# TensorE's turn with fewer changes between plain and rounded work, and the values projected into a score bank

### What does this kernel compute?

```python
xn = layernorm(x)                                   # 8 x 1024 x 256
# attention: 16 heads of 16, each query sees itself and the 63 keys before it
q, k, v = (xn @ w + b, split into heads)            # q and k are RMS-normalised per head
scores = q k^T / 4, masked to the window
attn = softmax(scores + log(fitness))               # fitness is one factor per row, it cancels in the softmax
a = (attn @ v) @ wo + bo
# experts: top 2 of 8, the 16384 (token, choice) rows sorted by expert and cut into 8 equal chunks
h = gelu(chunk @ W1[e])                             # 256 -> 1024
eo = h @ W2[e]                                      # 1024 -> 256, added back with the routing weight
return x + a + ffn
```

### Which lines change?

TensorE's order in a turn is changed: both transposes of the exponentials stand together behind the first hidden quarter; the second and third quarters run without transposes between them; the transposes of the sums, the product with the values, and the transposes of x and of q and k follow as one stretch; then the fourth quarter, the values' projection and the output projection. The values' projection writes the score bank S[:, 2] instead of M. It waits for `at_ready` (the attention's product has been read from that bank), the scores wait for `v_ready` (the values have been read from it), and the projection of q and k waits for `acc_done` (the residual has been read from M). The orders of ScalarE and VectorE are changed with it: the sums are kept after the second GELU, the third GELU comes before the high part of the attention; the values and the low part of x are made before the residual, and the third low part of the hidden layer after it.

```diff
--- before.py
+++ after.py
@@ -593,17 +593,18 @@
                 exponentials(i)
                 if ahead:
                     gelu(i + 1, 0)
-                keep_l(i)
-                if ahead:
                     gelu(i + 1, 1)
                 if last:
                     act.wait_ge(s["y_ps"], i + 1)
                     weights_hi(e + 1, 2)
+                keep_l(i)
+                if ahead:
+                    gelu(i + 1, 2)
+                attention_hi(i)
+                if last:
                     weights_hi(e + 1, 3)
-                attention_hi(i)
                 if ahead >= 1:
                     move_halo(i + 1)
-                    gelu(i + 1, 2)
                     keep_q(i + 1)
                 if ahead >= 2:
                     x_hi(i + 2)
@@ -741,8 +742,8 @@
                 else:
                     dve.wait_ge(s["halo_moved"], t)
                 dve.wait_ge(s["v_ps"], t + 1)
-                V.tensor_tensor(v0[WIN:P, :], M[0:WIN, 0:D], bv_b[0:WIN, :], ALU.add)
-                V.tensor_tensor(v1[:, :], M[:, 0:D], bv_b, ALU.add).then_inc(s["v_ready"], 1)
+                V.tensor_tensor(v0[WIN:P, :], S[0:WIN, 2, 0:D], bv_b[0:WIN, :], ALU.add)
+                V.tensor_tensor(v1[:, :], S[:, 2, 0:D], bv_b, ALU.add).then_inc(s["v_ready"], 1)
 
             def rows_lo(t):
                 dve.wait_ge(s["gTh_ready"], t + 1)
@@ -906,15 +907,16 @@
                     split(i + 1, 0)
                 attention_rows(i)
                 if ahead >= 1:
+                    keep_k(i + 1)
+                attention_lo(i)
+                if ahead >= 1:
                     split(i + 1, 1)
-                attention_lo(i)
-                residual(i)
-                if ahead >= 1:
-                    keep_k(i + 1)
-                    split(i + 1, 2)
                     values(i + 1)
                 if ahead >= 2:
                     x_lo(i + 2)
+                residual(i)
+                if ahead >= 1:
+                    split(i + 1, 2)
                 if last:
                     weights_lo(e + 1, 2)
                     weights_lo(e + 1, 3)
@@ -1040,7 +1042,7 @@
                     last.then_inc(s["ends_mm"], 1)
 
             def project_v(t):
-                split_product(M[:, 0:D], lambda c: xTh[:, c, :], lambda c: xTl[:, c, :],
+                split_product(S[:, 2, 0:D], lambda c: xTh[:, c, :], lambda c: xTl[:, c, :],
                               lambda c: wqkvh[:, c, 2 * D:3 * D], lambda c: wqkvl[:, c, 2 * D:3 * D], DC).then_inc(s["v_ps"], 1)
 
             def transpose_rows(t):
@@ -1154,39 +1156,35 @@
                               lambda c: woh[:, c, :], lambda c: wol[:, c, :], DC).then_inc(s["o_ps"], 1)
 
             def turn(e, i, first, last_turn, ahead=2):
+                pe.wait_ge(s["v_ready"], i + 1)
                 scores(i, first)
-                pe.wait_ge(s["v_ready"], i + 1)
+                pe.wait_ge(s["acc_done"], i + 1)
                 if ahead >= 1:
                     project_qk(i + 1)
                     transpose_rows(i + 1)
                 expert_pair(i, e)
-                transpose_exp(i, 0)
                 if last_turn:
                     pe.wait_ge(s["w_split"], (e + 1) * PIECES + 2)
                 if ahead >= 1:
                     pe.wait_ge(s["gT_ready"], i + 2)
                     hidden(i + 1, 0)
+                transpose_exp(i, 0)
                 transpose_exp(i, 1)
                 if ahead >= 1:
-                    hidden(i + 1, 1, 0, HIDDEN // 2)
+                    hidden(i + 1, 1)
+                    hidden(i + 1, 2)
                 transpose_sums(i)
-                if ahead >= 1:
-                    hidden(i + 1, 1, HIDDEN // 2, HIDDEN)
                 values_product(i)
-                if ahead >= 1:
-                    hidden(i + 1, 2)
                 if ahead >= 2:
                     pe.wait_ge(s["y_evicted"], i + 2)
                     transpose_x(i + 2)
                 if ahead >= 1:
                     pe.wait_ge(s["l_kept"], i + 1)
                     transpose_qk(i + 1)
+                    hidden(i + 1, 3)
+                    pe.wait_ge(s["at_ready"], i + 1)
+                    project_v(i + 1)
                 project_out(i)
-                if ahead >= 1:
-                    hidden(i + 1, 3, 0, HIDDEN * 3 // 4)
-                    pe.wait_ge(s["acc_done"], i + 2)
-                    project_v(i + 1)
-                    hidden(i + 1, 3, HIDDEN * 3 // 4, HIDDEN)
 
             with pe.Fori(0, NE - 1) as e:
                 turn(e, e * UE, True, False)
```

### Where does the old version spend its time?

The page is one execution under the profiler, slowest core; times in us unless marked ns, Lnnn a source line. Parts: engine busy times, 40 slices in busy tenths (PEclk is TensorE's granted clock), DMA queues, the critical chain, the costliest instruction groups (busy, mean ns, idle before and its releaser), DMA issues.

```text
span 1447.4 us, 42805 instructions
## 1 busy us (share of the span) xinstructions
PE 1303.7 (90%) x15407; PEld 1219.0 (84%) x15408; DVE 1092.0 (75%) x1950; ACT 1039.5 (72%) x3316; POOL 959.3 (66%) x925
## 2 busy tenths in 40 slices
PE   5757999999999999999999999999999999999900
PEld 5736999899998999898989999899989998999800
DVE  7696777877777777877777777777787777777688
ACT  4655777878787787877787788787777778777700
POOL 6306777777777777776777777777777777777500
PEclk8968999999999999999999999999999999999955
DMA  9601112110121112111120112111111112011099
GB/s 302 237 0 55 38 36 65 59 36 29 33 94 33 33 36 65 54 36 35 60 65 29 33 36 86 37 36 36 59 61 36 33 62 66 30 34 36 27 339 361
DMA packets 68557, 102.67 MB, mean 71 GB/s; under 512 B 7592, under 2 KB 50096, under 8 KB 68528
## 3 DMA queue, kind: packets, MB, share of 16 engines
q1 hardware_dynamic: 47536, 60.33, 12.5%
q0 software_dynamic: 12288, 33.57, 7.4%
q10 hardware_dynamic: 8704, 8.39, 1.7%
HBM read 68.71 MB, written 33.55 MB: 71 GB/s over the span
## 4 chain that ended last, share of the span: by engine, by line
PE 74%; DVE 8%; issue 7%; DMA 4%; ACT 3%; POOL 3%; SPq 1%; DVEq 0%; POOLq 0%; ACTq 0%
PE hidden_ps L1067 23%; PE ffn_ps L1119 18%; PE attn_ps L967 12%; PE scores_ps L1105 4%; PE scores_ps L1147 4%; PE scores_ps L1126 3%; DMA out_dram<-raw 3%; ACT scratch L565 3%; PE scores_ps L1059 2%; PE scores_ps L1134 2%; PE hidden_ps L1053 2%; DVE scratch L787 1%; PE ffn_ps L1010 1%; POOL xy L420 1%; PE hidden_ps L996 1%
## 5 line engine op out<-in xcount | busy, mean ns | idle before, releaser
L565 ACT ACTIVATE scratch<-scores_ps,nmax 128x64 f32<-128x64 f32 x1024 | 303.7, 350 | 75.4 <-DVE nmax L840 75.4
L400 POOL TENSOR_TENSOR rms<-rms,minus_half 128x32 f32<-128x32 f32 x64 | 349.4, 5459 | 5.3
L1067 PE MATMUL hidden_ps<-gTh,w1h 128*128 128x256 f32 x1024 | 309.8, 303 | 1.5 <-issue 1.5
L1119 PE MATMUL ffn_ps<-w2h,hh 128*128 128x256 f32 x1024 | 289.0, 282 | 0.0
L1067 PE MATMUL hidden_ps<-gTl,w1h 128*128 128x256 f32 x1024 | 287.1, 280 | 0.0
L1067 PE MATMUL hidden_ps<-gTh,w1l 128*128 128x256 f32 x1024 | 286.8, 280 | 0.0
L1119 PE MATMUL ffn_ps<-w2h,hl 128*128 128x256 f32 x1024 | 283.2, 277 | 0.0
L1119 PE MATMUL ffn_ps<-w2l,hh 128*128 128x256 f32 x1024 | 283.1, 277 | 0.0
L565 ACT ACTIVATION_READ_ACCUMULATOR scratch<-scores_ps,nmax 128x1 f32 x1024 | 250.2, 244 | 0.0
L1067 PEld LDWEIGHTS hidden_ps<-gTh,w1h 128*128 128x128 f32 x1024 | 193.6, 189 | 14.3 <-issue 14.3
L760 DVE TENSOR_TENSOR hl<-hf,hh 128x512 fp32r<-128x512 f32 x256 | 181.1, 707 | 17.7 <-ACT hh L542 17.7
(11 more groups left out here) (182 smaller groups left out, 2997.6 us busy)
## 6 DMA issues: line engine op xcount, KB each, us to landing
raw<-in_L_ffn_W_dram SPq DMA_DIRECT2D x32, 512.0 KB, 4.0
xn_all<-in_L_attn_x_dram SPq DMA_DIRECT2D x16, 512.0 KB, 8.8
normed_rows<-xn_all SPq DMA_DIRECT2D x16, 512.0 KB, 6.4
xres<-in_L_attn_x_dram SPq DMA_DIRECT2D x64, 128.0 KB, 2.0
side<-expert_rows SPq DMA_DIRECT2D x16, 512.0 KB, 5.6
out_dram<-raw ACTq DMA_DIRECT2D x32, 256.0 KB, 6.0
hf<-expert_rows SPq DMA_DIRECT2D x8, 512.0 KB, 5.7
xy<-expert_rows SPq DMA_DIRECT2D x8, 512.0 KB, 5.7
```

Source lines behind the costliest of these rows:

```text
L400: step(nc.gpsimd.tensor_tensor(rms[:, :], rms[:, :], minus_half[:, :].to_broadcast([P, 2 * H]), ALU.pow), base)
L565: ex = nc.scalar.activation(e_sb[:, jj * DC + ag % DC, ag // DC, :], S[:, jj, ag * P:ag * P + WIN], ACT.Exp, bias=nmax[:, u:u + 1], accum_ ...
L1067: return MM(HB[:, q % 2, (f % 2) * UNIT:(f % 2 + 1) * UNIT], (w1h, w1l, w1h)[k][:, c, f * P:(f + 1) * P], (gTh, gTh, gTl)[k][:, c, :], sta ...
L1119: last = MM(FM[:, n * D:(n + 1) * D], h[:, c, rows], w[:, c, :], start=(c == 0 and k == 0), stop=(c == FCH - 1 and k == 2))
```

### How long did it take before?

| | |
|---|---|
| time, median of 3 | 1450.5 us (1447.18 to 1452.9) |
| the profiled execution | 1449.2 us, span 1447.4 us |
| TensorE busy (PE) | 1303.7 us, 90% |
| its weight loads (PEld) | 1219.0 us, 84% |
| VectorE (DVE) | 1092.0 us, 75% |
| ScalarE (ACT) | 1039.5 us, 72% |
| GpSimd (POOL) | 959.3 us, 66% |
| chain that ended last | PE 74%, DVE 8%, issue 7%, DMA 4%, ACT 3%, POOL 3% |
| its largest lines | first expert layer L1067 23%, second L1119 18%, projections L967 12% |

### What happened to the run time?

New time over old: 1.0195, so slower.

The changed kernel took 1480.0 us (median of 4, 1473.3 to 1483.6) against 1451.1 us for the kernel before: 1.0195 times as long, with a 95% interval of 1.0171 to 1.0218. Timed once more on another occasion it took 1475.3 us against 1452.8, a ratio of 1.0146 (1.0125 to 1.0168). It is 22 to 29 us slower. The profiled execution took 1473.3 us and has a span of 1471.6 us, 24.2 us over that of before.

What follows compares the result with a forecast made beforehand. The prediction took TensorE's own order to bound the 64 turns. A turn of 17.73 plus 1.30 us made 19.03 against 19.05, so nothing gained; with 4 us of small costs it gave 1453 us, range 1438 to 1468.

Steps and rivals of the forecast that it cites:

- new wait of the scores for the evicted values: On TensorE ahead of the scores: 1.30 us from last value product to scores, of which output projection fills about 0.8.
- the mechanism: Between last value product and scores, TensorE waits for VectorE to evict the values; six output products are too few.
- the wait and the savings cancel: In a plain turn on TensorE: 17.73 us plus 1.30 gives 19.03 us against 19.05, nothing gained over some 62 turns.
- The hand-over: From last value product to scores: 1.30 us, with TensorE starting some 0.06 us after VectorE's second addition ends at 717.96.
- The savings: On TensorE in each turn: about 0.4 us from fewer returns to rounded work and no wait before the output projection.
- three returns from plain to rounded work: On TensorE, three of seven such returns in a turn go, 0.08 us each, 0.24 us a turn.
- the output projection's wait: On TensorE, 0.17 us for its low part, which goes as it now stands behind the values' projection.
- The turn that the prediction read: In the kernel before, one plain turn of 19.05 us, from scores at 698.23 to scores at 717.28.
- the small terms: Scores' merge on VectorE and the seven turns where experts change: a few microseconds, taken as 4 in all.
- The merge of the scores on VectorE: Queued on VectorE behind the residual and one more low part; its cost is within the 4 us in all.
- the expert changes: In seven turns the kept sums stand behind a weight conversion; their cost is within the 4 us in all.

### Why was the prediction wrong?

The measured 1480 us (and 1475 us) lies above the range of 1438 to 1468 that went with a forecast of 1453 us.

**The main cause is the new wait of the scores for the evicted values.** With values projected into a score bank, TensorE may not start the next scores before VectorE has read that bank. The last value product starts 1.48 us ahead of the scores; without a wait they would come after 0.91 us (0.11 from the last value product to the first output product, 0.70 for the output projection's six products and 0.1 for the change to the scores, which the kernel before shows behind its last hidden products), so TensorE stands idle for 0.57 us in each of some 62 turns, 35 us. Three runs show that this is the cause. The wait alone, with nothing regrouped, made the kernel before 49.5 us slower (1500.1 us in one execution against 1450.6). The changed kernel without one of VectorE's two additions (0.43 us; the values of 64 rows are left out, TensorE's work is the same) took 1451.9 us against 1450.6 of before. With four hidden products moved between the values and the scores, and one low part out of VectorE's way, the complete kernel took 1450.8 us where the changed one took 1475.3. A fourth run put the values back into the projection bank and kept the regrouping: 1458.8 us, 14 to 21 us less than the changed kernel, but above the 1438 to 1450 expected of it, as the eviction now held up the output projection's operand by 0.2 us.

**Right: the mechanism.** The prediction named this wait, put it between the last value product and the scores, and found the output projection too short to fill it.

**Wrong: that the wait and the savings cancel.** The prediction's sum was 17.73 us from the scores to the last value product and 1.30 us from there to the next scores, 19.03 us against 19.05. Measured were 17.92 (the turn's 19.40 less 1.48) and 1.48 us, 19.40 us against 19.13. A turn was to become 0.02 us shorter and became 0.27 us longer. The 0.29 us between them are two terms:

- The hand-over, 0.18 us too small. The prediction let TensorE start 0.06 us after VectorE's second addition, from one other wait: the output projection's weight load at 714.32 behind a low part that ended at 714.26. Behind the values it took 0.25 us (711.60 to 711.85). With the wait for the values put last of the three ahead of the scores it took 0.15 us, so about 0.1 us is the two waits behind it; the rest was not resolved. The Trainium skill, in "Perfetto Trace Analysis", section "DVE / Act Engine Instruction", has the reported end of a VectorE instruction ahead of the moment at which its semaphore update is visible to other engines; the trace agrees in that VectorE's slice ends at 711.60 and TensorE's next load starts at 711.82 with nothing recorded between.
- The savings, 0.11 us too large. The prediction counted 0.41 us: 0.24 for three returns from plain to rounded work and 0.17 for the output projection's wait. It left out what plain work costs once it stands together. The stretch from the transposes of the exponentials to the values' product and the first three hidden quarters fell only from 6.86 to 6.69 us, 0.17 us. In it the hidden products became 0.41 us shorter (4.69 to 4.28): 0.24 for the three returns, as predicted, 0.1 for the change into the values' product, which had stood behind hidden products, and the rest mostly a closer spacing in the first quarter. The transposes became 0.24 us longer (1.08 to 1.32): the eight of the exponentials take 0.79 us in a row where two groups of four took 0.36 each, and the four of the sums, now directly ahead of the values' product, 0.53 instead of 0.36. The transposes of x, q and k with the output's wait went from 0.75 to 0.63. That is 0.3 us in all.

The turn that the prediction read, 19.05 us, was a short one (most plain turns of the kernel before last 19.13). As both sides of its comparison were built on it, this is no part of the miss, though it made the new path 0.08 us too short by itself.

A plain turn thus gains 0.30 us and loses 0.57, from 19.13 to 19.40 us, or 13 us over 47 plain turns. Two more differences add up with it to the 24 us by which the profiled spans differ:

- In 12 of the 47 plain turns of the changed kernel, the 48 second-layer products stand 0.12 us apart instead of 0.115 (5.74 us instead of 5.54), and in most of these the values' product takes about 1.28 us up to the next work instead of 1.09. Eleven last 19.7 to 19.9 us, one 20.2. They add about 5 us, for which the prediction had no term. The six kernels profiled with the values in the score bank, the one with nothing regrouped among them, have 11 to 22 such turns of 47; the two with the values in the projection bank have none. So the slower spacing goes with the bank in these profiles and not with the regrouping; why is open, and filling the wait doesn't end it.
- The pairs of turns at an expert's change grew from 42.3 to 43.1 us on average, 6 us in all over seven pairs, and each pair has two of the new waits (1.14 us).

**Wrong: the small terms.** The merge of the scores on VectorE and the expert changes were put at 4 us in all. The first stands in none of TensorE's waits; the second is the 6 us above, for which the two waits in each pair are enough.

**Why the wait stands ahead of all scores.** The scores write the four banks in turn, and the third product already writes the one that holds the values, so in this order only two of 32 products could go ahead of VectorE's read. No run tried an order in which that bank comes last. The Trainium skill, "PSUM — Partial Sum Buffer", section "PSUM bank collisions raise a hardware error", says that two engines may not access the same bank and quadrant at once, whatever the addresses. No run here shows such a collision, as every kernel orders the two; the price of ordering them is what the 0.57 us shows.

### What carries over to other kernels?

Where a result moves into another buffer, write down from the last product to the first user of that buffer what lies on the other engine (here two additions, 0.85 us), what leads to it and away (0.38 and 0.25 us), and how much own work stands between (here 0.9 us against 1.48). If it is short, the order within the turn can be kept and a few products moved: four of them, with one low part moved on VectorE so that it doesn't delay the values, were worth 24.5 us, and only with them did the kernel come out level with the one before (0.998). It did not come out ahead, although fewer changes of kind save 0.3 us a plain turn, as the slower spacing of the second layer stood in 22 of its 47 plain turns. Take a hand-over's price from the same kind of place (same number of waits ahead of the work), count what the work that is put together costs as well as what the removed changes give, and take the turn's length as the median of many turns, not from one.

### What did the runs show of the hardware that was not expected?

- A rounded product that is the first behind transposes has a record of 0.36 us against 0.28 and lets the next start after 0.20 us instead of 0.12, so a return costs 0.08 us. But a rounded product behind other rounded work has the same 0.36 us where TensorE stood idle just before it (the output projection in the kernel with the values back in the projection bank: the last hidden product at 719.77, the output product at 720.08, the next at 720.27). The long record doesn't tell a change of kind from a pause.
- Rounded products of 256 columns run at two spacings at the same full clock (granted 1.00): 5.54 or 5.74 us for 48, the same through the whole turn's second layer. None of the 47 plain turns has the slower one in the two kernels that project the values into the projection bank, and 11 to 22 have it in the six profiles with the score bank. The cause stays open.
- A change into 32-row or 64-row work costs too: in the changed kernel four transposes ahead of the values' product take 0.53 us where four ahead of rounded work take 0.36. The Trainium skill, "TensorEngine Tiling (Array Packing)", section "Key Properties", says that a change of the tiling mode drains TensorE; the trace agrees with the 0.17 us more, though it can't tell a drain from another pause there.
